# Two small products in plain float32 on parts of TensorE's array, instead of split halves on the whole of it

**Trace summary.** The page is one execution under the profiler, slowest core; times in us unless marked ns, Lnnn a source line. Parts: engine busy times, 40 slices in busy tenths (PEclk is TensorE's granted clock), DMA queues, the critical chain, the costliest instruction groups (busy, mean ns, idle before and its releaser), DMA issues.

```text
span 544.1 us, 8894 instructions
## 1 busy us (share of the span) xinstructions
PE 532.3 (98%) x2607; PEld 449.8 (83%) x2607; DVE 430.4 (79%) x1026; ACT 419.7 (77%) x943; POOL 169.8 (31%) x181
## 2 busy tenths in 40 slices
PE   8999999999999999999999999999999999999993
PEld 7978888888888888888888888888888888888881
DVE  4735788878797887878798887879788787978785
ACT  4545676878797887879788787879788787889774
POOL 1032415141422405142331514142240514333204
PEclk9999999999999999999999999999999999999998
DMA  8990708054290918357090927529091734712134
GB/s 303 147 171 2 78 0 78 1 70 164 37 197 0 169 63 112 119 54 178 13 187 31 150 81 72 160 34 197 0 162 69 114 117 55 177 59 96 40 116 155
DMA packets 152246, 54.78 MB, mean 101 GB/s; under 512 B 133796, under 2 KB 133796, under 8 KB 152228
## 3 DMA queue, kind: packets, MB, share of 16 engines
q1 hardware_dynamic: 152064, 54.54, 50.3%
q10 hardware_dynamic: 164, 0.03, 0.0%
HBM read 37.78 MB, written 16.78 MB: 100 GB/s over the span
## 4 chain that ended last, share of the span: by engine, by line
PE 89%; DVE 3%; DMA 3%; SPq 2%; ACT 1%; POOL 0%; issue 0%; ACTq 0%; DVEq 0%
PE ring L1141 68%; PE p_banks L1056 12%; PE o_bank L1056 7%; DMA x_in<-in_x_dram 2%; SPq L277 2%; PE ring L1078 1%; DVE xt_raw L743 1%; DVE y_both L694 1%; DMA x_res<-in_L_gnn_W_lang_dram 1%; DVE x_res L859 1%; PE ring L1056 0%; DVE k_sb L841 0%; POOL xt_pair L349 0%; ACT k_turned L517 0%; PE p_banks L1050 0%
## 5 line engine op out<-in xcount | busy, mean ns | idle before, releaser
L349 POOL TENSOR_TENSOR xt_pair<-xt_raw,xt_hi 128x512 fp32r<-128x512 f32 x64 | 84.2, 1318 | 249.3 <-ACT xt_hi L461 249.1
L1141 PE MATMUL ring<-xt_hi,tri_hi 128*128 128x512 f32 x320 | 124.6, 389 | 0.4 <-DVE y_both L694 0.4
L1141 PE MATMUL ring<-xt_pair,tri_hi 128*128 128x512 f32 x320 | 124.5, 389 | 0.0
L1141 PE MATMUL ring<-xt_hi,tri_lo 128*128 128x512 f32 x320 | 124.5, 389 | 0.0
L694 DVE TENSOR_TENSOR y_both<-ring,y_both 128x512 fp32r<-128x512 f32 x128 | 85.9, 684 | 19.9 <-ACT y_both L425 15.3
L1141 PE MATMUL ring<-wvo_hi,xt_hi 128*128 128x512 f32 x256 | 99.9, 390 | 0.0
L1141 PE MATMUL ring<-wvo_lo,xt_hi 128*128 128x512 f32 x256 | 99.8, 390 | 0.0
L1141 PE MATMUL ring<-wvo_hi,xt_pair 128*128 128x512 f32 x256 | 99.6, 389 | 0.0
L425 ACT CAST y_both<-ring 128x512 fp32r<-128x512 f32 x128 | 72.9, 583 | 31.7 <-PE ring L1141 28.5
L1056 PEld LDWEIGHTS p_banks<-y_both,xt_pair 128*128 128x128 f32 x512 | 67.1, 190 | 5.0 <-DVE y_both L694 1.2
L1141 PEld LDWEIGHTS ring<-xt_hi,tri_hi 128*128 128x128 f32 x320 | 60.1, 188 | 13.2 <-DVE y_both L694 0.8
(11 more groups left out here) (129 smaller groups left out, 816.4 us busy)
## 6 DMA issues: line engine op xcount, KB each, us to landing
x_in<-in_x_dram SPq DMA_DIRECT2D x64, 256.0 KB, 5.9
x_res<-in_x_dram SPq DMA_DIRECT2D x16, 1024.0 KB, 5.3
out_dram<-x_res SPq DMA_DIRECT2D x64, 256.0 KB, 3.7
x_res<-in_L_gnn_W_lang_dram SPq DMA_DIRECT2D x4, 256.0 KB, 3.5
x_in<-in_L_gnn_W_O_dram SPq DMA_DIRECT2D x4, 256.0 KB, 4.8
x_res<-in_L_gnn_W_grav_dram SPq DMA_DIRECT2D x4, 256.0 KB, 5.6
xt_raw<-in_L_gnn_W_V_dram SPq DMA_DIRECT2D x4, 256.0 KB, 6.5
mask<-in_adj_dram ACTq DMA_DIRECT2D x2, 16.0 KB, 5.7
```

The costliest lines, as they stand in the source:

```text
L349: nc.gpsimd.tensor_tensor(xt_lo[parity][:, c], xt_raw[:, c, :].rearrange("p (t n) -> p t n", t=T), xt_hi[parity][:, c, :].rearrange("p (t ...
L1141: done = nc.tensor.matmul(dst[:], lhs_t, rhs, start=m == 0, stop=m == len(terms) - 1)
```

**Timings so far.**

| | before |
|---|---|
| median of 3 runs | 545.66 us (545.22 to 545.7) |
| profiled execution, its own time | 545.96 us |
| its span | 544.1 us |
| mean granted TensorE clock | 0.997 of full speed |
| TensorE matmul busy | 532.3 us (98%), 2607 matmuls |
| VectorE busy | 430.4 us (79%) |
| ScalarE busy | 419.7 us (77%) |
| GpSimd busy | 169.8 us (31%) |
| chain that ended last | TensorE 89% of it: ring fills 68%, P 12%, K u 7% |

**Reference program.**

```python
z_l = einsum('bnd,ed->bne', h, W_lang)
z_g = einsum('bnd,ed->bne', h, W_grav)
v   = einsum('bnd,ed->bne', h, W_V)
zn  = z_l / max(norm(z_l), 1e-8)
A_l = max(einsum('bnd,bmd->bnm', zn, zn), 0) * not_eye
sq  = sum(z_g * z_g)
d2  = max(sq + swapaxes(sq) - 2 * einsum('bnd,bmd->bnm', z_g, z_g), 0)
A_g = exp(-d2 / (2 * sigma * sigma)) * not_eye
K   = w_l * row_stochastic(A_l * adj) + (1 - w_l) * row_stochastic(A_g * adj)
out = einsum('bnm,bmd->bnd', K, v)
return layernorm(x + einsum('bnd,ed->bne', out, W_O))
```

**Patch.** P and K u no longer use split halves. P multiplies x and y in plain float32: for each 64-token half of a tile a stationary block of 128 rows x 64 columns, whose result goes to its own 64 partitions of one bank. K u multiplies the transposed K, kept as 64x64 blocks, with u in plain float32, four blocks on the four quarters of the array, with the two graphs of a tile in different banks. So y and u are stored once, from each bank by one engine alone (`TAKER`), and gone are the subtractions for them, the paired copy of x (`pair_up`), the addition and move of P's parts (`add_p`, `move_p`, `mix`), and the two halves of K (`kernel_hi`, `kernel_lo`). The transposed x gets two buffers. The output of a tile now holds other rows, so the residual is loaded and the result stored in transfers of 64 partitions. The order of the work on all engines is rewritten; K u comes as two steps of a pair instead of four of a tile.

```diff
+    TAKER = dict(zip(USES, ("act", "dve", "act", "act", "act", "dve", "act", "dve", "act", "dve", "act", "dve")))
...
-    x_t = x.rearrange("b n d -> (b n) d").rearrange("(g t p) d -> g p t d", t=T, p=P)
+    x_t = x.rearrange("(g r a h) n d -> g r a n h d", r=PAIRS, a=2, h=2)
...
-        y_both = sb("y_both", [P, C, 2, 2, GT], F32R)
-        u_hi = [sb(f"u_hi{i}", [P, T, D], F32R) for i in range(2)]
-        u_lo = [sb(f"u_lo{i}", [P, T, D], F32R) for i in range(2)]
+        y = sb("y", [P, C, 2, GT])
+        u = [sb(f"u{i}", [P, T, D]) for i in range(2)]
...
             def load_residual(g):
-                sp.dma_start(x_res[g % 2][:], x_t[g]).then_inc(x_res_loaded[g % 2], DMA)
+                for r in range(PAIRS):
+                    for a in range(2):
+                        sp.dma_start(x_res[g % 2][a * N:(a + 1) * N, 2 * r:2 * r + 2, :], x_t[g, r, a]
+                                     ).then_inc(x_res_loaded[g % 2], DMA)
+            def store_tile(g, t):
+                for a in range(2):
+                    sp.dma_start(out_t[g, t // 2, a, t % 2], x_res[g % 2][a * N:(a + 1) * N, t, :]).then_inc(stored, DMA)
...
+            def take(i, parity, *use, winding=False):
+                act.wait_ge(ring_ready, uses_to(i, use, winding))
+                nc.scalar.copy(place_of(parity, use), bank_of(i, use, winding)[:]).then_inc(taken["act"], 1)
...
+            def take(i, parity, *use, winding=False):
+                dve.wait_ge(ring_ready, uses_to(i, use, winding))
+                nc.vector.tensor_copy(place_of(parity, use), bank_of(i, use, winding)[:]).then_inc(taken["dve"], 1)
...
-                for h in range(2):
-                    dst = p_bank[a].rearrange("p (s k h m) -> p s k h m", s=2, k=2, h=2)[:, :, :, h, :]
-                    tok = slice(t * P + h * N, t * P + (h + 1) * N)
-                    done = product(dst, [(both[:, c, t, h * P:(h + 1) * P], y_both[:, c, :, :, tok])
-                                         for c in range(C)])
+                for c in range(C):
+                    for h in range(2):
+                        tok = slice(t * P + h * N, t * P + (h + 1) * N)
+                        done = nc.tensor.matmul(dst[h * N:(h + 1) * N, a], xt_raw[parity][:, c, tok], y[:, c, :, tok],
+                                                start=c == 0, stop=c == C - 1)
                 done.then_inc(p_ready, 1)
...
-                product(o_bank_of(g, t, winding)[:], three(kt_hi[:, t, :], kt_lo[:, t, :], u_hi[parity][:, t, :],
-                                                           u_lo[parity][:, t, :])).then_inc(o_ready, 1)
+                for a in range(2):
+                    t = 2 * pair + a
+                    for h in range(2):
+                        rows = slice(h * N, (h + 1) * N)
+                        done = nc.tensor.matmul(o_bank_of(g, 2 * pair + h, winding)[a * N:(a + 1) * N, :],
+                                                k_turned[rows, 1, t, :], u[parity][rows, t, :], start=True, stop=True)
+                done.then_inc(o_ready, 1)
...
                 fill(i, parity, "u", 0, finish=finish)
-                inner_products(i, parity, 0)
-                inner_products(i, parity, 1)
-                fill(i, parity, "u", 1)
+                inner_products(i, parity, 0, finish=finish)
+                inner_products(i, parity, 1, finish=finish)
+                inner_products(i, parity, 2, finish=finish)
+                inner_products(i, parity, 3, finish=finish)
+                fill(i, parity, "u", 1, ahead_of_last=lambda: wait_before(0))
                 attend_before(0)
-                inner_products(i, parity, 2)
+                fill(i, parity, "u", 2, ahead_of_last=lambda: wait_before(1))
                 attend_before(1)
-                inner_products(i, parity, 3)
-                attend_before(2)
-                fill(i, parity, "u", 2, halfway=lambda: attend_before(3))
                 fill(i, parity, "u", 3)
```

More of the change, by code:

```diff
@@ L121, in graph_attention_kernel @@
         x_in = sb("x_in", [P, C, GT])
-        xt_raw = sb("xt_raw", [P, C, GT])
+        xt_raw = [sb(f"xt_raw{i}", [P, C, GT]) for i in range(2)]
         x_res = [sb(f"x_res{i}", [P, T, D]) for i in range(2)]
         xt_hi = [sb(f"xt_hi{i}", [P, C, GT], F32R) for i in range(2)]
-        xt_pair = [sb(f"xt_pair{i}", [P, C, T, 2 * P], F32R) for i in range(2)]
-        xt_lo = [pair[:, :, :, N:N + P] for pair in xt_pair]
-        y_both = sb("y_both", [P, C, 2, 2, GT], F32R)
-        y_hi, y_lo = y_both[:, :, 0], y_both[:, :, 1]
-        u_hi = [sb(f"u_hi{i}", [P, T, D], F32R) for i in range(2)]
-        u_lo = [sb(f"u_lo{i}", [P, T, D], F32R) for i in range(2)]
-        raw = {"lang": x_res[0], "grav": x_res[1], "v": xt_raw, "o": x_in}
+        xt_lo = [sb(f"xt_lo{i}", [P, C, GT], F32R) for i in range(2)]
+        y = sb("y", [P, C, 2, GT])
+        u = [sb(f"u{i}", [P, T, D]) for i in range(2)]
+        spare = [sb(f"spare{i}", [P, C, D], F32R) for i in range(4)]
+        raw = {"lang": x_res[0], "grav": x_res[1], "v": xt_raw[1], "o": x_in}
         split = {
-            "lang": (y_hi[:, :, 0, :], y_lo[:, :, 0, :]),
-            "grav": (y_hi[:, :, 1, :], y_lo[:, :, 1, :]),
-            "v": (xt_hi[1], u_lo[1]),
-        }
-        wo_t_hi, wo_t_lo = u_hi[0], u_lo[0]
-        p_sb = sb("p_sb", [P, PAIRS, 2, 2, 2, N])
-        p_far = sb("p_far", [P, PAIRS, 2, 2, N])
+            "lang": (spare[0], spare[1]),
+            "grav": (spare[2], spare[3]),
+            "v": (xt_hi[1], xt_lo[1]),
+        }
+        wo_t_hi, wo_t_lo = spare[0], spare[1]
         p_mix = sb("p_mix", [P, PAIRS, 2, 2, N])
+        p_turned = sb("p_turned", [P, PAIRS, 2, 2 * 2 * N])
         s_sb = sb("s_sb", [P, 2, T, N])
-        p_turned = p_sb[:].rearrange("p b a k h m -> p b (a k h m)").rearrange("p b (s x) -> p b s x", s=2)
         half_sq = sb("half_sq", [P, 2, T])
@@ L172, in graph_attention_kernel @@
         ring = [bank(f"ring{i}") for i in range(RING)]
-        p_banks = ctx.enter_context(nc.psum_tensor("p_banks", [P, 2 * D], F32))
-        p_bank = [p_banks[:, a * D:(a + 1) * D] for a in range(2)]
+        p_bank = [bank(f"p_bank{a}") for a in range(2)]
         o_bank = [bank(f"o_bank{a}") for a in range(2)]
@@ L214, in graph_attention_kernel @@
         normed, pool_normed, dve_normed = sem("normed"), sem("pool_normed"), sem("dve_normed")
-        u_raw_done, u_lo_done = sem("u_raw_done"), sem("u_lo_done")
         Z, A, B_ = G - 3, G - 2, G - 1
-        WINDING = ([(A, use) for use in USES[0:9]] +
+        WINDING = ([(A, use) for use in USES[0:10]] +
                    [(B_, use) for use in USES[0:8]] +
-                   [(A, use) for use in USES[9:12]] +
+                   [(A, use) for use in USES[10:12]] +
                    [(B_, use) for use in USES[8:12]])
@@ L230, in bank_of, with takes_to, place_of, use_before @@
             return ring[(WINDING.index((i, use)) if winding else USES.index(use)) % RING]
+        def takes_to(i, use, winding=False):
+            who = TAKER[use]
+            every = sum(TAKER[v] == who for v in USES)
+            if winding:
+                return every * A + sum(TAKER[v] == who for _, v in WINDING[:WINDING.index((i, use)) + 1])
+            return every * i + sum(TAKER[v] == who for v in USES[:USES.index(use) + 1])
+        def place_of(parity, use):
+            return y[:, use[2], use[1], :] if use[0] == "y" else u[parity][:, use[1], :]
+        def use_before(i, use, winding=False):
+            if winding:
+                n = WINDING.index((i, use)) - RING
+                return (*WINDING[n], True) if n >= 0 else (Z, USES[n], False)
+            n = USES.index(use) - RING
+            return (i, USES[n], False) if n >= 0 else (i - 1, USES[n], False)
         O_BANKS = {A: (o_bank[0], o_bank[1], p_bank[0], p_bank[1]), B_: ring}
@@ L483, in copy_p @@
                     act.wait_ge(s_ready, PAIRS * (i - 1) + pair + 1)
[L484 to L492, removed]
+                nc.scalar.copy(p_mix[:, pair].rearrange("p a k m -> p (a k m)"), p_bank[pair][:, 0:2 * P]
+                               ).then_inc(p_copied, 1)
             def cross_p(i, pair):
@@ L518, in cross_k @@
                 done.then_inc(k_crossed, 1)
[L520 to L525, removed]
             def squares(g, parity, t, at=0):
@@ L540, in body, with take_here @@
             def body(i, parity, finish=True, close=True):
-                def take(*use):
-                    take_hi(i, parity, *use)
-                take("y", LANG, 3)
+                def take_here(*use):
+                    take(i, parity, *use)
                 if finish:
-                    cross_rows(i - 1)
+                    cross_p(i - 1, 1)
+                take_here("y", LANG, 3)
+                take_here("y", GRAV, 0)
+                if finish:
                     exponential(i - 1)
[L549 to L553, removed]
+                transposed_hi(i + 1, 1 - parity, 0)
```

(170 more changed lines are left out.)

266 lines of the change are left out of this document (79 added, 187 removed).

**Effect.** Change in run time: -0.77%.

The changed kernel takes 541.5 us (median of 4 runs, 541.35 to 541.68) against 545.68 us for the kernel before in the same session: a ratio of 0.9923, 95% interval 0.9906 to 0.994. It is faster by 4.2 us, where 12.7 had been forecast. A change of less than 2% counts as "same", and to that the forecast had given 0.05.

A forecast was written before the change was run, and what follows sets the result against it. TensorE was taken to bound the kernel, so P and K u decide: 545.7 less 14.4 for the products, plus 3 for partition changes, less 1.5 at the end, about 533 us, range 521 to 563.

The forecast's parts named there:

- What bounds the kernel: In the loop: TensorE has no gap, so relieving VectorE and ScalarE, some 80% busy, shortens no wait.
- The overlap: P on TensorE runs two products at a time on halves, K u four on quarters: 3.84 and 1.82 us a group.
- the strongest way to the other side: In K u only two of four quarters work together: 3.64 us, kernel about 562 us; slower had chance 0.35.
- The price of a plain product: On TensorE in P and K u: four split passes, 0.91 us for 512 columns and 0.24 for 128.
- the 14.4 forecast: P stays at 3.84 us and K u falls to 1.82: 0.9 us less in each of 16 groups, 14.4 us.
- the cost of changing the array's partition: On TensorE, six changes a group may give back some 2 to 4 us in all; 3 in the sum.
- The end: Before the last products the two rounded halves of K leave the chain, saving some 1.5 us.
- the doubled transfers: Loads and stores hide behind the rest, apart from a few tenths of a us at the end.

**Why the prediction was right in its direction and wrong in its size.**

**What bounds the kernel: right.** The prediction said that TensorE has no gap and that relief of the other engines buys nothing in the loop. VectorE's busy share fell from 79% to 62% and ScalarE's from 77% to 56%, and a group of eight graphs became only 0.21 us shorter (31.08 to 30.87 us), which the price of P and K u on TensorE accounts for (below).

**The overlap: right.** The prediction took two halves and four quarters of the array to work at the same time, and named as the strongest way to the other side that only two quarters would. With P in plain float32 on the whole array its 64 records took 7.06 us instead of 3.65; with the four products of a K u step on one quarter they took 3.58 us instead of 1.02. Both overlap fully. Had they not, the kernel would be 53 or 82 us slower, as those two runs were.

**The price of a plain product: a little too high.** It was estimated at four times a split matmul of the same columns, 0.91 us for 512 and 0.24 for 128; measured are 0.85 and 0.22 (two records of 0.110). The Trainium skill, page "FP8 and Floating Point Precision", section "TensorE Precision Notes", says that true float32 takes four passes through the array; these two prices, some 3.7 times the 0.227 and 0.06 us of one split matmul, come close. Without what it costs to enter and leave the divided array, P (64 records, two at a time) then takes 64 x 0.0548 = 3.51 us a group and K u 2 x 0.85 = 1.71, together 5.22 us against 6.56 before: 1.34 us a group, 21 us in 16 groups, even more than the 14.4 forecast.

**The step that failed: the cost of changing the array's partition.** The prediction allowed "some 2 to 4 us in all" for six changes a group, with no row behind it. Measured, each excursion to the divided array and back costs about 0.34 to 0.36 us over its products: 0.09 at the entry, 0.10 to 0.11 at the return, and 0.14 (P) to 0.17 (K u) once inside the stretch. A group has three (P, and two steps of K u): 0.34 + 2 x 0.36 = 1.06 us, 17 us in 16 groups. This is the main cause of the outcome: the gain on the products is real, 21 us, and four fifths of it go into entering and leaving the divided array.

Two kernels show that the excursions cost this, and not the products, their number or their type. With P cut into four pieces in the 14 groups of the loop, the same products in three more excursions a group, a group took 1.10 us more, 0.37 for each, and the kernel 557.12 us, 15.6 more. With P in plain float32 on the whole array (one run), one excursion a group fewer, a group took 3.29 us more where the products alone take 3.63 more: the 0.34 of that excursion were saved. The Trainium skill, page "TensorEngine Tiling (Array Packing)", section "Key Properties", says that a change of the tiling mode drains TensorE; the trace agrees, with 0.32 us to P's first start on halves and 0.23 on the whole array. It gives no price. In the trace the weight loads at both edges of a divided stretch start with their matmul, and elsewhere one matmul ahead of it; what makes up the fixed part inside a stretch was not tried.

By these prices a group should gain 1.34 - 1.06 = 0.28 us, or 0.23 at the 0.37 for each excursion that the four pieces gave; its period shows 0.21. By the 14th group's P this had put TensorE 2.9 us ahead (449.29 us against 452.15). It is 4.71 ahead at the last u fill: the rest arises in the last groups, which run in an order of their own, 0.7 of it from waits of TensorE that are gone. The two errors partly cancel: the products gained 21 us where 14.4 were forecast, and the changes took 17 where 3 were. With the right price of the products alone the same sum would have come to some 526 us, further from the 541.5 measured.

**The end: half right.** The prediction expected the end to gain 1.5 us, since the rounding of K into halves leaves the chain, and the doubled transfers to cost "a few tenths". From the last u fill to the last data the gain was 1.77 us; the lo half of u, for which TensorE had waited 1.1 us there, left the end too, and what each of the two gave was not separated. So this term came out right in size, and its reason only in part. But from there the stores took 5.37 us instead of 3.39, which gave back all of it: the last stores, now of 64 partitions, run at about 205 GB/s and stand behind each other. This second term was sized wrong, 2.0 us instead of a few tenths. With each tile stored in one transfer of 128 partitions the step took 3.34 us and the kernel 538.91 us; with two transfers of 128 partitions and half the columns, so as many and as large as the slow ones, 4.16 us and 540.36. So the partitions account for at least 1.2 us of the 2.0, as the rows were halved at the same time; the 0.8 us between that form and whole tiles come from the shorter rows or the number of transfers, which were not separated. The Trainium skill, page "SBUF — State Buffer", section "Door 1: The DMA port swizzle (why `[64,N]` ≈ `[32,N]`)", says that the rate of a transfer depends on how many of the 16 ports its partitions reach; 205 against 380 GB/s fits half of them.

Together: 4.71 us up to the last u fill, 1.77 from the end's chain, less 1.98 for the stores, makes the 4.5 us by which the spans differ (544.1 and 539.6).

**What to carry to other kernels.**

Small products on parts of the array can run truly side by side, even in plain float32 at 3.7 times the price of a split matmul; count the stretches, not only the columns, and give each stretch what it cost here, about a third of a microsecond: a short stretch (1 us for a step of K u) should be gathered with others of its kind before the array is divided. When a layout splits a tile's partitions, look at the last stores of the kernel: hidden everywhere else, transfers of half the partitions end it later. And two engines that were 80% busy beside one that is 100% busy gave nothing back in the loop when they were relieved. A gap between two starts is not yet a loss: add up the starts on both sides of it, or compare whole periods, before it is put down to a cause.

**What the runs showed of the hardware.**

- A plain float32 matmul appears as two weight loads and two matmul records; two products on two halves of the columns, or four on quarters, take the time of one (0.22 us for 128 columns, 0.85 for 512), beside the fixed cost of the stretch.
- A stretch on a divided array has a fixed cost of 0.34 to 0.37 us, of which 0.2 stand outside of the stretch, in the starts of the matmuls ahead of it and behind it.
- A plain float32 stretch on the undivided array has no such cost: with P on the whole array a group took 3.29 us more where its products take 3.63 more. The second fill matmul behind it starts 0.31 us after the first, but the first only 0.03 us after the last product.
- At the edges of a divided stretch the first weight load starts with its matmul (both at 202.28 us); among whole-array matmuls it starts one matmul ahead (201.74 for 201.96).
- Stores from 64 partitions ran at about 205 GB/s with the DMA engines shown as busy, from 128 partitions in rows of 2 KB at about 380, from 128 in rows of 1 KB at about 265.
